# Two attentions: probabilities and context turned by DMA transposition, lower halves mostly on GpSimd

## The diff under test

- The first attention takes the second's form: halves first, then one DMA transposition for both (`flash_*` now serves both, `second_*` is gone).
- The exponential's bias carries the scale (`shifted`), so ScalarE's upper half is a plain copy and the lower half a plain subtraction, which GpSimd can do. `on_vector` says which steps VectorE keeps: every second one in the first 30 steps of the first attention, every fourth one elsewhere, and the last two.
- ctxN is no longer loaded or split: each chunk's ctxT halves are turned by a DMA transposition. Its column scaling moves into `u_back`.
- The context product trails the scores by 5 steps (before 3 in the second attention) and has four PSUM banks; the addition trails by 7.
- The context's halves, the mask and the lower halves share GpSimd in a fixed order; masks, weights and 24 pieces of the experts' weights are issued one per step after that step's transposition. The quantisation of the last block's weights moves between GpSimd's steps in the second attention.

```diff
+BUFS = 4
+PV_LAG, ADD_LAG = 5, 7
+PV_BANKS = (4, 5, 6, 7)
+        MASK_AT = {1: 3, 4: 4, 7: 5, 10: 6}
+        WEIGHTS_AT = {2: ("par", par[:], "par"), 12: ("in1", w_qT, "wqT1"), 13: ("in1", wkT[:], "wkT1"),
+                      15: ("out0", wv[:], "wv0"), 16: ("out0", wo[:], "wo0"), 18: ("ffn", win[:], "win"),
+                      19: ("ffn", wout[:], "wout"), 21: ("small_attn", a_w[:], "a_w"), 22: ("delta", d_w[:], "d_w")}
+        EXPERTS_AT = {24 + j: i for j, i in enumerate((23, 0, 13, 1, 2, 14, 15, 16, 17, 3, 4, 18, 19, 5, 6, 7, 20, 21, 22,
+                                                       8, 9, 10, 11, 12))}
+        def on_vector(L, n):
+            if L == 0 and n < 30:
+                return n % 2 == 1
+            return n % 4 == 3 or n >= STEPS - 2
...
+            def turn_ctx(c):
+                part = slice(2 * c * CK, 2 * (c + 1) * CK)
+                sp.wait_ge(sem("ctxT_ready"), c + 1)
+                sp.dma_start_transpose(ctxN_parts[:, part].rearrange("p (t d) -> p t d", d=P),
+                                       ctxT_parts[:, part]).then_inc(sem(f"ctxN{c % 2}"), 16)
+            def turn(L, n):
+                sp.wait_ge(*lower_of(L, n))
+                if n >= BUFS:
+                    sp.wait_ge(sem("pv_done"), L * STEPS + n - BUFS + 1)
+                sp.dma_start_transpose(probsT_parts[:, n % BUFS, :, :].rearrange("p h (k r) -> p (h k) r", r=P),
+                                       halves[:, n % BUFS, :, :].rearrange("p h k -> p (h k)")).then_inc(
+                    sem(f"turned{n % BUFS}"), 16)
...
+            turn_ctx(0)
+            for n in range(STEPS):
+                turn(0, n)
+                if n % RT == 3 and n // RT + 1 < CH:
+                    turn_ctx(n // RT + 1)
+                if n in MASK_AT:
+                    load_mask(MASK_AT[n])
+                if n in WEIGHTS_AT:
+                    name, t, src = WEIGHTS_AT[n]
+                    load(name, t, src)
...
+                if n in EXPERTS_AT:
+                    load_expert(EXPERTS_AT[n])
...
             score(0)
             score(1)
-            for i in range(steps + 3):
-                if i + 2 < steps:
+            for i in range(STEPS + PV_LAG):
+                if i + 2 < STEPS:
                     score(i + 2)
-                if i >= 3:
-                    pv(i - 3)
+                if i >= PV_LAG:
+                    pv(i - PV_LAG)
+                else:
+                    stay_warm(pe, 7, 8)
...
+                act.wait_ge(sem("shifted"), base + n + 1)
+                act.activation(probs[:, n % BUFS, :], probs[:, n % BUFS, :], ACT.Exp, bias=shifted[:, n:n + 1],
+                               scale=-1.0, accum_out=chunksum[:, n:n + 1]).then_inc(sem("exp_done"), 1)
...
+                act.copy(halves[:, n % BUFS, 0, :], probs[:, n % BUFS, :]).then_inc(sem("upper_done"), 1)
...
+        def lower(eng, L, n):
+            eng.wait_ge(sem("upper_done"), L * STEPS + n + 1)
+            eng.tensor_tensor(halves[:, n % BUFS, 1, :], probs[:, n % BUFS, :], halves[:, n % BUFS, 0, :],
+                              ALU.subtract).then_inc(lower_of(L, n)[0], 1)
...
+                dve.wait_ge(sem("negmax_ready"), base + n + 1)
+                dve.tensor_scalar(shifted[:, n:n + 1], negmax[:, n + RT:n + RT + 1], PROB_LOG, None,
+                                  ALU.add).then_inc(sem("shifted"), 1)
...
+            for i in range(STEPS + ADD_LAG):
+                if i < STEPS:
+                    maximum(i)
+                if 2 <= i < STEPS + 2 and on_vector(L, i - 2):
+                    lower(dve, L, i - 2)
+                if i >= ADD_LAG:
+                    add(i - ADD_LAG)
...
+            for n in range(STEPS):
+                if not on_vector(0, n):
+                    lower(pool, 0, n)
+                c, part = 2 + n // 6, n % 6
+                if c < CH:
+                    if part == 0:
+                        ctxT_upper(c)
+                    if part == 2:
+                        ctxT_lower(c)
+                    if part == 4:
+                        mask(c)
```

More of the change, by code:

```diff
@@ L32 @@
 EXPERTS = 8
+PIECE = 512
 FF = 512
 FT = FF // P
+PIECES = 3 * EXPERTS * FF // PIECE
 AH, AD = 16, 8
@@ L44 @@
 MASKED = -1e20
-MASK_SLOTS = 5
+MASK_SLOTS = 6
 NEVER = -1e30
@@ L49 @@
 CTX_SCALE = 2.0 ** 14
-LEAD = 4
-TURN_BANKS = ((4, 6), (5, 5))
-PV_BANK = 7
+PROB_SCALE = 2.0 ** 11
+PROB_LOG = float(np.log(PROB_SCALE))
+STEPS = CH * RT
+BUFS = 4
+PV_LAG, ADD_LAG = 5, 7
+PV_BANKS = (4, 5, 6, 7)
 ROUND = 12582912.0
@@ L147, in build @@
         ch_back = sb("ch_back", [P, 1])
+        u_back = sb("u_back", [P, 1])
+        shifted = sb("shifted", [P, CH * RT])
         wq = sb("wq", [P, H * DK])
@@ L199, in build @@
         scrap = probs[:, 2:4, :].rearrange("p b k -> p (b k)")
-        probsT = sb("probsT", [P, 4, CK])
-        halves = sb("halves", [P, 4, 2, CK], F16)
+        probsT = sb("probsT", [P, BUFS, CK])
+        halves = sb("halves", [P, BUFS, 2, CK], F16)
         probsT_parts = probsT[:].rearrange("p b k -> p (b k)").bitcast(F16).rearrange("p (b h k) -> p b h k", b=4, h=2)
@@ L210, in build, with mask_raw @@
         UT = sb("UT", [P, RT, P])
+        def mask_raw(c):
+            if c < MASK_SLOTS:
+                return moe[:, NK + c * CK:NK + (c + 1) * CK].bitcast(I32)
+            return UT[:].rearrange("p r c -> p (r c)")[:, 0:CK].bitcast(I32)
         OT = sb("OT", [P, PAIRS, 2, S])
@@ L301, in build @@
                    "hidden": 16, "gate": 17, "mturned": 18, "y": 19}
-        DMAS = {"x": 1, "cst": 1, "par": 1, "in0": 2, "out0": 2, "in1": 2, "out1": 2, "small_attn": 1, "experts": 3,
+        DMAS = {"x": 1, "cst": 1, "par": 1, "in0": 2, "out0": 2, "in1": 2, "out1": 2, "small_attn": 1, "experts": PIECES,
                 "delta": 2, "ffn": 2}
@@ L308, in loaded, with lower_of, turned @@
                 eng.wait_ge(sem("ld_" + name), 16 * DMAS[name])
+        MASK_AT = {1: 3, 4: 4, 7: 5, 10: 6}
[8 more added lines that the diff above has]
+            return n % 4 == 3 or n >= STEPS - 2
+        def lower_of(L, n):
+            side = on_vector(L, n)
+            before = sum(on_vector(l, m) == side for l in range(L + 1) for m in range(STEPS if l < L else n))
+            return sem("lower_dve" if side else "lower_pool"), before + 1
+        def turned(L, n):
+            return sem(f"turned{n % BUFS}"), 16 * (L * STEPS // BUFS + n // BUFS + 1)
         @block.sync
@@ L319, in load_mask, with load_expert @@
             def load_mask(c):
-                keys, slot = slice(c * CK, (c + 1) * CK), c % MASK_SLOTS
-                if c >= MASK_SLOTS:
-                    sp.wait_ge(sem("mask_ready"), c - MASK_SLOTS + 1)
                 for a in range(2):
-                    sp.dma_start(mask_raw[a * S:(a + 1) * S, slot * CK:(slot + 1) * CK],
-                                 dram["mask"][:, keys]).then_inc(sem(f"ld_rest{c}" if c else "ld_mask0"), 16)
+                    sp.dma_start(mask_raw(c)[a * S:(a + 1) * S, :],
+                                 dram["mask"][:, c * CK:(c + 1) * CK]).then_inc(sem(f"ld_mask{c}"), 16)
+            def load_expert(i):
+                a, b = i * PIECE, (i + 1) * PIECE
+                if a < NK:
+                    sp.wait_ge(sem("ctxT_ready"), min((b - 1) // CK, CH - 1) + 1)
+                if b > NK and a < NK + MASK_SLOTS * CK:
+                    sp.wait_ge(sem("mask_ready"), min((b - 1 - NK) // CK, MASK_SLOTS - 1) + 1)
+                name, at = ("gateT", "upT", "downT")[a // (EXPERTS * FF)], a % (EXPERTS * FF)
+                sp.dma_start(moe[:, a:b], dram[name][:, at:at + PIECE]).then_inc(sem("ld_experts"), 16)
+            def turn_ctx(c):
[10 more added lines that the diff above has]
+                    sem(f"turned{n % BUFS}"), 16)
             for c in range(CH):
@@ L331, in _ @@
                     load_mask(0)
[L332 to L353, removed]
+            load_mask(1)
+            load_mask(2)
+            turn_ctx(0)
[8 more added lines that the diff above has]
+                    load(name, t, src)
+                if n == 22:
+                    load("delta", w1s[:], "w1s")
+                if n in EXPERTS_AT:
+                    load_expert(EXPERTS_AT[n])
             sp.wait_ge(sem("y_ready"), 1)
@@ L356, in _ @@
             load("out1", wo[:], "wo1")
[L357 to L363, removed]
+            for n in range(STEPS):
+                turn(1, n)
             sp.wait_ge(sem("result"), 1)
@@ L369, in flash_pe @@
         def flash_pe(pe, L):
[L370 to L463, removed]
-                act.wait_ge(nm_ready, base + n + 1)
-                new = negmax[:, bass.ds(n + RT, 1)]
-                act.activation(alpha[:, bass.ds(n, 1)], negmax[:, bass.ds(n, 1)], ACT.Exp, bias=new, scale=-1.0)
-                act.activation(probs[:, r % 4, :], probs[:, r % 4, :], ACT.Exp, bias=new, scale=-1.0,
-                               accum_out=chunksum[:, bass.ds(n, 1)]).then_inc(exp_done, 1)
```

(192 more changed lines are left out.)

94 lines of the change are left out of this document (10 added, 84 removed).

## The computation

```python
x = x + _L0_xattn_ref(_layernorm(x), ctx_1024, mask, W_q, W_k, W_v, W_o)   # 16 heads of 64, masked
x = x + _L0_attn_ref(...)                                                  # self attention, 64 tokens
x = x + _L0_ffn_ref(...)                                                   # 8 experts, top 2
x = x + _L1_xattn_ref(...)                                                 # cross attention, then a self attention
x = x + _L1_attn_ref(...)                                                  # gated delta rule
x = x + _L1_ffn_ref(...)                                                   # quantised feed-forward

# a cross attention
q, k, v = heads(x @ W_q), heads(ctx @ W_k), heads(ctx @ W_v)
attn = softmax(mask(q @ k.T / 8))
out = merge(attn @ v) @ W_o
```

## The kernel as it stood

| | |
|---|---|
| time, median of 3 runs | 519.54 us (518.85 to 519.69) |
| profiled execution, its own time | 516.45 us |
| its span | 514.7 us |
| PE busy | 461.9 us (90%) |
| DVE busy | 405.4 us (79%) |
| ACT busy | 291.3 us (57%) |
| POOL busy | 125.2 us (24%) |
| L402, tile turns on PE, first attention | 392, 95.4 us |
| L650, lower halves on DVE, second attention | 56, 60.8 us |
| transpositions by DMA (L361) | 56, median 4.4 us to landing |

### Its profile

One profiled execution on the slowest core, in us unless ns is written; L12 is line 12 of the kernel. 1 busy time (PEld: TensorE's weight loads), 2 busy tenths in 40 slices (PEclk: granted clock), 3 DMA queues, 4 the chain that ended last, 5 costly groups with the idle time before them and its releaser, 6 DMA issues.

```text
span 514.7 us, 11912 instructions
## 1 busy us (share of the span) xinstructions
PE 461.9 (90%) x4537; PEld 388.6 (75%) x4537; DVE 405.4 (79%) x945; ACT 291.3 (57%) x588; POOL 125.2 (24%) x94
## 2 busy tenths in 40 slices
PE   7999999999999998989995899999899969983876
PEld 6978888888888888879992666666666658881765
DVE  3869999998888889444368799999999983458753
ACT  1257776767777776044108688888888850242030
POOL 1399999940000000000044000000000000029510
PEclk8599999999999999995899799999999989997889
DMA  8732222449000000200003799999999991000000
GB/s 287 245 88 71 66 70 66 167 176 395 2 0 0 1 0 2 83 2 1 1 0 45 150 179 179 178 180 174 192 179 177 189 167 28 1 1 1 0 1 3
DMA packets 108027, 48.22 MB, mean 94 GB/s; under 512 B 102912, under 2 KB 103120, under 8 KB 107600
## 3 DMA queue, kind: packets, MB, share of 16 engines
q1 hardware_dynamic: 107696, 46.59, 41.0%
q10 hardware_dynamic: 288, 1.05, 0.5%
HBM read 21.91 MB, written 0.03 MB: 43 GB/s over the span
## 4 chain that ended last, share of the span: by engine, by line
PE 56%; DVE 16%; DMA 12%; issue 7%; POOL 4%; ACT 2%; SPq 1%; DVEq 0%; POOLq 0%; ACTq 0%
PE ps L430 13%; PE ps L387 12%; DMA probsT<-halves 10%; PE ps L402 8%; DVE probs L644 5%; PE ps L764 4%; PE ps L1011 4%; PE ps L597 3%; DVE halves L650 2%; DMA moe<-in_ctxT 2%; PE ps L584 2%; PE ps L1018 2%; POOL moe L1258 2%; PE ps L794 1%; POOL moe L1253 1%
## 5 line engine op out<-in xcount | busy, mean ns | idle before, releaser
L387 PE MATMUL ps<-ctxT_parts,GT_parts 128*128 (+1 forms) x336 | 101.7, 353 | 0.0
L402 PE MATMUL ps<-cst,probs 128*128 128x128 f32 x392 | 95.4, 273 | 0.7 <-DVE probsT L553 0.7
L597 PE MATMUL ps<-ctxN,probsT 128*128 128x128 f16 x1176 | 77.3, 223 | 18.3 <-DMA probsT<-halves 18.3
L597 PEld LDWEIGHTS ps<-ctxN,probsT 128*128 128x128 f16 x1176 | 71.1, 100 | 29.4 <-DMA probsT<-halves 24.3
L759 POOL TENSOR_TENSOR rstd<-veps,cst 128x1 f32<-128x1 f32 x6 | 3.3, 555 | 327.0 <-DVE veps L750 327.0
L430 PE MATMUL ps<-ctxN,probsT 128*128 (+1 forms) x1176 | 76.9, 219 | 1.9 <-ACT probsT L479 1.2
L584 PE MATMUL ps<-ctxT_parts,GT_parts 128*128 128x512 f16 x336 | 73.5, 356 | 3.5 <-DVE negmax L644 3.5
L553 DVE SCALAR_TENSOR_TENSOR probsT<-ps,probsT 128x512 f16<-128x512 f32 x112 | 64.5, 617 | 13.6 <-ACT probsT L476 13.3
L430 PEld LDWEIGHTS ps<-ctxN,probsT 128*128 128x128 f16 x1176 | 70.9, 98 | 4.6 <-ACT probsT L479 1.6
L644 DVE CUSTOM_DVE_ANT_0 probs<-ps,zero,negmax 128x896 f32<-128x896 f32 x56 | 67.4, 1205 | 3.9 <-PE ps L584 3.7
L522 DVE CUSTOM_DVE_ANT_0 probs<-ps,maskb,negmax 128x896 f32<-128x896 f32 x56 | 67.3, 1203 | 2.9 <-PE ps L387 2.9
(11 more groups left out here) (353 smaller groups left out, 609.6 us busy)
## 6 DMA issues: line engine op xcount, KB each, us to landing
moe<-in_ctxT SPq DMA_DIRECT2D x7, 448.0 KB, 9.0
moe<-in_mask SPq DMA_DIRECT2D x14, 224.0 KB, 4.7
moe<-in_ctxN SPq DMA_DIRECT2D x7, 448.0 KB, 3.8
moe<-in_gateT SPq DMA_DIRECT2D x1, 2048.0 KB, 8.0
moe<-in_upT SPq DMA_DIRECT2D x1, 2048.0 KB, 12.5
moe<-in_downT SPq DMA_DIRECT2D x1, 2048.0 KB, 17.0
wv<-in_wv SPq DMA_DIRECT2D x2, 512.0 KB, 4.1
wo<-in_wo SPq DMA_DIRECT2D x2, 512.0 KB, 5.1
```

What stands on the lines that cost most here:

```text
L387: ins = pe.matmul(ps[:, 2 * b + h, 0:width], GT_parts[:, g_part, r * P:(r + 1) * P], ctxT_parts[:, bass.ds(2 * c * CK + (c_part * CK + at) ...
L402: ins = pe.transpose(ps[:, TURN_BANKS[k // 4][r % 2], (k % 4) * P:(k % 4 + 1) * P], probs[:, r % 4, k * P:(k + 1) * P], ident)
L597: ins = pe.matmul(ps[:, 6 + n % 2, 0:D], probsT_parts[:, b, p_part, k * P:(k + 1) * P], ctxN_parts[:, at:at + D], start=(p_part == 0 and c ...
```

## Measured

The edit cost 3.2% of the run time.

The changed kernel takes 534.69 us (median of 10 runs, 527.49 to 541.16), the kernel before 514.45 us (10 runs, 510.75 to 519.69): slower, ratio 1.0317, 95% interval 1.0253 to 1.0381. Some runs on either side are slowed, at a lower TensorE clock; the ratios here leave them out, the medians don't. The profiled execution takes 529.98 us, with a span of 528.1 us against 514.7 us.

The account below looks back on a forecast made before the run. With tile turns off TensorE, it would still set the second attention's pace, and DMA was allowed 2.7 us per step in the first. Gains of 12 and 14 us, 26 off 519.5, gave 494 us, range 476 to 522.

Parts of the forecast that it names:

- tile turns were the first attention's load on TensorE: First attention: TensorE is the bound, busy 180.37 of 183.00 us, turning seven tiles of probabilities in each of 56 steps.
- VectorE would need about 2 us per step: Second attention: VectorE loses three lower halves in four, 1.09 us per step, gains one small addition, then needs about 2 us.
- the second attention would step at TensorE's pace, 2.31 us: Second attention: 56 steps of 2.31 us, 129 us, plus 18 us filling and draining make 147, a gain of 12 us.
- loads and turns would let the first attention step at 2.7 us: First attention: an estimated 2.7 us per step, since DMA also carries loads; 151 us and 18 make 169, gaining 14 us.
- the worst case: DMA full at 2.52 us per turn: second attention stays, first takes 205 us, about 542 us overall; chance of slower 0.17.

## Looking back

### Why the prediction was wrong

The forecast was 494 us, faster than the 519.54 us measured then; the change is slower by 3%, 534.69 us against 514.45 us. The main cause is a wait between VectorE and GpSimd: the change put most lower halves on GpSimd, and VectorE's update of the running denominator, which reads two tensors from SBUF, does not end before a lower half that GpSimd is running (1.89 us). It went from 0.21 us to a median of 1.20 us in the second attention. With that update alone rewritten to read one tensor the kernel took 518.84 us (ratio to the kernel before 1.0061, where the change stood at 1.0317), and the second attention fell from 165.6 to 149.7 us. The second cause is the transfers in the first attention: with the experts' weights alone moved behind it the kernel took 516.0 us (ratio 1.0074) and the first attention fell from 192.8 to 181.1 us. With both it took 499.56 us, 3% below the kernel before (ratio 0.9701).

- **That tile turns were the first attention's load on TensorE: right.** TensorE was busy for 180.37 of 183 us there, and for 150.99 of 195 us after the change. It stopped being the bound; something slower took over.
- **That VectorE would need about 2 us per step: this is the step that failed for the second attention.** The sum took 1.09 us off VectorE for three steps in four and priced what stayed at its old length. One of the pieces that stayed, the update of the denominator, 0.21 us in the trace before, was priced from an attention in which GpSimd did nothing. VectorE's busy time in the stage rose from 147.14 to 153.42 us with less work, and it stayed the bound at 2.7 to 2.85 us per step (2.52 before). With the one-tensor update it was busy for 77.35 of 90 us, about 2 us per step of 2.37, so the sum was right but for the wait. The trace before held a hint that was not read: the same update in the first attention had a median of 210 ns but a longest of 2074 ns, and GpSimd was splitting the context there.
- **That the second attention would step at TensorE's pace, 2.31 us: right once the wait is gone.** With the one-tensor update the scores start every 2.37 us (275.2 to 408.0 us, 56 steps), TensorE is busy for 88.73 of 90 us, and the gain over the kernel before is 158.0 less 149.7, 8.3 us, where 12 were forecast.
- **That loads and turns would let the first attention step at 2.7 us: mis-sized.** It stepped at 3.1 us (scores from 25.0 to 198.7 us, 56 steps). It was a free allowance, 0.18 us above the 2.52 us of the second attention before, so 10 us in all for the loads; the sum was in the text, as the worst case: 159 us of turns, 28 us of loads and 18 of filling, 205 us, against 192.8 measured. Issuing the loads from ScalarE instead of SyncE left the first attention at 191.7 us, so it is the transfers under this load and not the issuing engine that pace it.
- **The worst case named, DMA engines full at one turn per 2.52 us in both attentions: half right.** It held for neither attention as told: the second turns every 2.37 us when nothing else holds it. In the first the transfers did bind, and the worst case's time (542 us) came near the measured one. That is luck in part: rewriting the update alone took 15.9 us off the second attention, a wait that neither case had.

What stays open is how far the rate of the DMA engines and how far the round trip of a turn through four buffers pace the first attention, in the changed kernel and in the 173.0 us that are left with the update rewritten and the weights moved (issue 2.1 us, landing 4.9 us by the medians from 116 to 191 us there); no run changed the buffers.

### What to carry to other kernels

Before moving work from VectorE to GpSimd, list the VectorE instructions that will run beside it and read two tensors from SBUF: here even a 128x1 one did not end before GpSimd's subtraction, up to 1.80 us for 0.21, while the forms with a pointer scalar or with one operand in PSUM kept their length. When an engine's work shrinks and its busy time doesn't, look for an instruction whose shortest and median durations have parted. Loads that share the DMA engines with transpositions do not become free by being spread one per step: count the bytes of the stage against the rate measured in it, and put off what is needed only later.

### What the runs showed of the hardware

- VectorE's update of 128x1 with two SBUF tensors ends when GpSimd's 128x896 subtraction of two tensors ends (360.81 us in the steps shown; within 0.02 us for all 35 in the second attention that met one). Beside a GpSimd `tensor_scalar` of one tensor it took 0.21 to 0.57 us and ended first (four times there). VectorE's own lower half, two SBUF tensors as well, lasted 2.47 us at 90.59 us, behind GpSimd's scaling of the context, against 1.08 us alone. The same update as a `tensor_scalar` of one tensor and two pointer scalars lasted 260 to 275 ns throughout, beside GpSimd or not.
- A transposition's issue on SyncE has no fixed price: 1.29 us at its shortest, a median of 1.5 us in the second attention of the changed kernel, 2.1 us and up to 3.9 us in its first, and 2.6 us there from 116 to 191 us when ScalarE issued the loads.
- The profile's DMA share passes 1 without telling the rate: 1.19 at 192 GB/s in the second attention with the one-tensor update, where only turns run, and 1.17 at 231 GB/s from 116 to 191 us of the changed kernel, where loads run beside them. The Trainium skill, DMA: Bandwidth & Descriptors, section Latency and other measured facts, gives 261 GB/s for DMA transpositions with a non-contiguous middle dimension. No run here shows whether these are of that kind, or how fast turns alone could go: with the update rewritten and the experts' weights moved, from 116 to 191 us, they moved 200 GB/s, and with loads beside them 238 GB/s (the loads on ScalarE).
